# Eight of a pair's twenty probability blocks turned by VectorE, with transfers inside the chip laying them out

## What was changed

For each head, the six blocks below the first column are (1,1), (2,1), (3,1), (2,2), (3,2), (3,3). Those six of both heads of a pair are still turned by TensorE, in three groups of four. The four blocks (i, 0) of each head are turned by VectorE: two `transpose` instructions turn every 32x32 square of `prob` into `blocks`, and sixteen transfers on the sync queue move the squares between partitions into `pt0`, which the value matmuls read. `blocks` is one buffer, `pt0` has two. Before it writes `blocks` again VectorE waits for the transfers of the pair before. The order of the parts changes, and the end of the last row is computed and stored in two halves, without GpSimd's last addition. The diff, cut to its core (blank lines left out):

```diff
@@ -38,13 +38,10 @@
     PT_OFF = [0, 512, 896, 1152]
-    PT_COLS = 1280
-    CHUNKS = [
-        ([(i, 0) for i in range(4)], 0),
-        ([(i, 1) for i in range(1, 4)], 512),
-        ([(2, 2), (3, 2), (3, 3)], 896),
-    ]
+    PT_COLS = 768
+    TURNED = [(h, i, j) for h in range(2) for i, j in ((1, 1), (2, 1), (3, 1), (2, 2), (3, 2), (3, 3))]
+    BLOCKS = 2 * TILES * P
@@ -64,13 +61,11 @@
     ORDER = {
         "pe": [("scores", 1), ("scores", 2), ("scores", 0), ("scores", 3), ("turn", 0), ("turn", 1), ("turn", 2),
-               ("items", 0), ("turn", 3), ("turn", 4), ("turn", 5), ("rows", 1), ("project", 0), ("items", 1),
-               ("rows", 0), ("values", 0)],
-        "act": [("scores", 1), ("turn", 0), ("scores", 2), ("scores", 0), ("turn", 3), ("scores", 3), ("items", 0),
-                ("items", 1), ("rows", 0), ("values", 0)],
-        "dve": [("rows", 0), ("scores", 1), ("scores", 2), ("scores", 0), ("turn", 1), ("turn", 2), ("scores", 3),
-                ("inverse", 0), ("rows", 1), ("turn", 4), ("rows", 3), ("items", 0), ("turn", 5), ("inverse", 1),
-                ("rows", 2)],
+               ("items", 0), ("project", 0), ("rows", 1), ("items", 1), ("values", 0), ("rows", 0)],
+        "act": [("scores", 1), ("scores", 2), ("scores", 0), ("turn", 0), ("items", 0), ("scores", 3), ("items", 1),
+                ("values", 0), ("rows", 0)],
+        "dve": [("rows", 0), ("scores", 1), ("scores", 2), ("scores", 0), ("scores", 3), ("blocks", 0), ("rows", 1),
+                ("inverse", 0), ("items", 0), ("turn", 1), ("turn", 2), ("inverse", 1), ("rows", 2), ("rows", 3)],
         "pool": [("rows", 0), ("split", 0), ("inverse", 0), ("inverse", 1), ("rows", 1)],
     }
@@ -154,7 +149,9 @@
             v_sb = [sb(ctx, f"v_sb{i}", [P, TILES, H // 2 * DH]) for i in range(2)]
             prob = sb(ctx, "prob", [P, 4, P_COLS])
             neg_s = [sb(ctx, f"neg_s{i}", [P, 2, (i + 1) * P]) for i in range(TILES)]
-            pt = [sb(ctx, f"pt{i}", [P, PT_COLS]) for i in range(4)]
+            pt = sb(ctx, "pt", [P, 4 * PT_COLS])
+            pt0 = sb(ctx, "pt0", [P, 2, 4, BLOCKS // 4])
+            blocks = sb(ctx, "blocks", [P, BLOCKS])
             q_sb = [sb(ctx, f"q_sb{i}", [P, S]) for i in range(2)]
             k_sb = [sb(ctx, f"k_sb{i}", [P, S]) for i in range(2)]
             h_f = gated
@@ -255,6 +256,15 @@
         def projected(b, s):
             return (b, s - 2) if s >= 2 else (b - 1, PAIRS + s - 2)
+        def pt_place(s, g):
+            base = 2 * s % 4 * PT_COLS
+            if g == 0:
+                return pt[:, base:base + 512]
+            if g == 1:
+                return pt[:, base + 512:base + 1024]
+            return pt[:, base + 1024:base + 1536]
         def tile_count(b, pair, i, h):
@@ -383,6 +395,23 @@
                 sp.dma_start(bg_sb[:, :, t, :], bg_d.partition_broadcast(P)).then_inc(ld_ffn, 16)
+            def blocks_step(b, s):
+                sp.wait_ge(dve_blocks, b * PAIRS + s + 1)
+                sp.sem_inc(sp_waited, 1)
+                after(sp, pe_pv, b * PAIRS + s - 1)
+                width = BLOCKS // 4
+                for j in range(4):
+                    for i in range(4):
+                        sp.dma_start(pt0[32 * j:32 * j + 32, s % 2, i, :],
+                                     blocks[32 * i:32 * i + 32, j * width:(j + 1) * width]).then_inc(blocks_in, 16)
+            for s in range(PAIRS):
+                blocks_step(0, s)
+            with sp.Fori(1, B) as b:
+                for s in range(PAIRS):
+                    blocks_step(b, s)
             out_v = out.rearrange("b (t p) d -> b p t d", p=P)
             def spread(k, q):
@@ -409,8 +438,13 @@
                     store(0, pb)
             loops(sp, body)
-            store(1, PAIRED - 1)
-            sp.wait_ge(stored, 16 * B)
+            for half in range(2):
+                sp.wait_ge(dve_res, B + half)
+                sp.dma_start(out_v[B - 1, :, 2 * half:2 * half + 2, :],
+                             x_sb[:, (B - 1) * S + half * HALF:(B - 1) * S + (half + 1) * HALF].rearrange("p (t d) -> p t d", d=D)
+                             ).then_inc(stored, 16)
+            sp.wait_ge(stored, 16 * (B + 1))
         @block.tensor
@@ -475,38 +509,45 @@
                     nc.tensor.matmul(ps[bank + h][:, col:col + (i + 1) * P], q_sb[pair % 2][half, tok], k_sb[pair % 2][half, keys],
                                      start=True, stop=True).then_inc(pe_s, 1)
+            def weights_of(pair, h, j):
+                if j == 0:
+                    return pt0[:, pair % 2, :, :].rearrange("p i (h t x) -> p h t i x", h=2, t=TILES)[:, h, :, :, :]
+                start = (2 * pair + h) % 4 * PT_COLS + PT_OFF[j] - S
+                return pt[:, start:start + S - j * P]
             def values(b, s):
                 row, pair = weighted(b, s)
                 if pair % (PAIRS // 2) == 0:
                     after(pe, act_item["v"], nth("v", TILES * (pair * 2 // PAIRS) + TILES - 1, row))
                 if there(b):
-                    after(pe, act_pt, b * H + 2 * s + 2)
+                    after(pe, act_pt, b * PAIRS + s + 1)
                 else:
                     after(pe, act_att, row * PAIRS + pair)
-                after(pe, dve_pt, (row * PAIRS + pair) * 4 + 4)
+                    after(pe, act_pt, row * PAIRS + pair + 1)
+                after(pe, dve_pt, (row * PAIRS + pair) * 2 + 2)
+                after(pe, blocks_in, (row * PAIRS + pair) * 256 + 256)
                 for j in range(TILES):
                     for h in range(2):
                         head = pair * 2 + h
                         v = slice(head % (H // 2) * DH, (head % (H // 2) + 1) * DH)
                         last = nc.tensor.matmul(ps[4][h * DH:(h + 1) * DH, j * P:S], v_sb[head * 2 // H][:, j, v],
-                                                pt[head % 4][:, PT_OFF[j]:PT_OFF[j] + S - j * P],
+                                                weights_of(pair, h, j),
                                                 start=(j == 0), stop=(j == TILES - 1))
                 last.then_inc(pe_pv, 1)
-            def turn(b, u, c):
-                if u % 2 == 0 and c == 0:
-                    after(pe, pool_prob, (b * PAIRS + u // 2) * 2 + 2)
-                    after(pe, act_att, b * PAIRS + u // 2 - 1)
-                elif c == 0:
-                    after(pe, act_pt, b * H + u)
-                elif u % 2:
-                    after(pe, dve_pt, (b * H + u - 1) * 2 + c)
-                elif there(scored(b, u // 2)[0]):
-                    after(pe, dve_min, tile_count(*scored(b, u // 2), 1, c - 1) + 1)
-                for z, (i, j) in enumerate(CHUNKS[c][0]):
+            def turn(b, s, g):
+                if g == 0:
+                    after(pe, pool_prob, (b * PAIRS + s) * 2 + 2)
+                    after(pe, act_att, b * PAIRS + s - 1)
+                elif there(scored(b, s)[0]):
+                    after(pe, dve_min, tile_count(*scored(b, s), 1, g - 1) + 1)
+                else:
+                    after(pe, dve_pt, (b * PAIRS + s) * 2)
+                for z, (h, i, j) in enumerate(TURNED[4 * g:4 * g + 4]):
                     col = P_OFF[i] + j * P
-                    last = nc.tensor.transpose(ps[4 + c][:, z * P:(z + 1) * P], prob[:, u % 4, col:col + P], ident[:, :])
+                    last = nc.tensor.transpose(ps[4 + g][:, z * P:(z + 1) * P], prob[:, (2 * s + h) % 4, col:col + P], ident[:, :])
                 last.then_inc(pe_t, 1)
             def project(b, pair):
@@ -651,8 +692,25 @@
             pe.wait_ge(ld_ffn, 16 * (3 + TILES))
             loops(pe, body)
-            expert(LAST, PAIRED * R - 1)
-            finish(1, PAIRED - 1)
+            n, e, q = LAST, LAST % E, PAIRED * R - 1
+            pe.wait_ge(dve_share, q * UNITS + n - 1)
+            pe.wait_ge(dve_lo, q * (UNITS * FC) + n * FC + FC)
+            for half in range(2):
+                y, cols = ps[5 + half][:, 0:HALF], slice(half * HALF, (half + 1) * HALF)
+                for c in range(FC):
+                    last = nc.tensor.matmul(y, w2_hi[:, e, c, :], hid_hi[n % 2][:, c, cols], start=(c == 0), stop=False)
+                    last = nc.tensor.matmul(y, w2_hi[:, e, c, :], hid_lo[n % 2][:, c, cols], start=False, stop=False)
+                    last = nc.tensor.matmul(y, w2_lo[:, e, c, :], hid_hi[n % 2][:, c, cols], start=False, stop=(c == FC - 1))
+                last.then_inc(pe_y, 1)
+            pe.wait_ge(dve_res, B - 1)
+            for half in range(2):
+                pe.wait_ge(dve_fin, B + half)
+                for t in range(2):
+                    tok = slice((2 * half + t) * P, (2 * half + t + 1) * P)
+                    last = nc.tensor.transpose(ps[7 if half == 0 else 4][:, t * P:(t + 1) * P], fin[1][:, tok], ident[:, :])
+                last.then_inc(pe_fin, 1)
@@ -699,9 +757,9 @@
                 nc.scalar.activation(att[pair % 2][:, :], ps[4][:, :], ACT.Identity,
```

(61 more changed lines are left out.)

## The program it belongs to

```python
def attn(x):                                  # x: 8 x 512 x 128
    q, k, v = (einsum("bpm,hmd->bphd", x, W) + b for W, b in (...))
    logits = einsum("bqhd,bkhd->bhqk", q, k) / sqrt(64)
    logits = where(causal, -1e5, logits)      # key > query is masked
    attn = einsum("bhqk,bkhd->bqhd", softmax(logits), v)
    return einsum("bqhd,hdm->bqm", attn, O_w) + O_b
def ffn(cur):                                 # 4 experts, 4 rounds
    for r in range(4):
        w = top_2_softmax(cur @ Wg[r] + bg[r])
        cur = cur + sum_e(w[e] * (gelu(cur @ W1[e] + b1[e]) @ W2[e] + b2[e]))
    return cur
x = x + ga * attn(layernorm(x) * (1 + ca) + sa)
x = x + gb * ffn(layernorm(x) * (1 + cb) + sb)
```

## The kernel as it stood

| | before |
|---|---|
| time, median of 3 runs (lowest to highest) | 1406.48 us (1406.46 to 1406.63) |
| the profiled execution: its own time, its span | 1406.45 us, 1404.5 us |
| busy over the span: TensorE, VectorE, ScalarE, GpSimd | 98%, 73%, 76%, 47% |
| busy in 200 to 600 us (attention), us of 400 | 399.58, 296.36, 296.13, 255.91 |
| granted TensorE clock in 200 to 600 us | 1.00 |
| chain that ended last: TensorE, VectorE, ScalarE | 91%, 4%, 2% |

### Profiler output for the unedited kernel

The page is one execution under the profiler, slowest core; times in us unless marked ns, Lnnn a source line. Parts: engine busy times, 40 slices in busy tenths (PEclk is TensorE's granted clock), DMA queues, the critical chain, the costliest instruction groups (busy, mean ns, idle before and its releaser), DMA issues.

```text
span 1404.5 us, 27659 instructions
## 1 busy us (share of the span) xinstructions
PE 1372.5 (98%) x7374; PEld 1032.7 (74%) x7374; DVE 1025.4 (73%) x2934; ACT 1067.7 (76%) x2438; POOL 653.6 (47%) x892
## 2 busy tenths in 40 slices
PE   6999999999999999998899999999999999999998
PEld 4666676666666666664688888788888888888886
DVE  5768778686777768674877777777777777777776
ACT  5777777767777777774777888778887887888786
POOL 4666656666666656665433333333323333333332
PEclk9999999999999999999899999999999999999999
DMA  7000000000000000000010102111111101121011
GB/s 192 3 1 2 1 1 0 1 0 1 0 0 1 0 1 0 1 1 1 31 61 31 60 32 69 39 60 53 38 68 38 60 30 60 43 63 61 30 61 46
DMA packets 37923, 43.60 MB, mean 31 GB/s; under 512 B 13717, under 2 KB 19402, under 8 KB 37834
## 3 DMA queue, kind: packets, MB, share of 16 engines
q1 hardware_dynamic: 37690, 42.29, 9.5%
q10 hardware_dynamic: 144, 0.39, 0.1%
HBM read 40.31 MB, written 2.36 MB: 30 GB/s over the span
## 4 chain that ended last, share of the span: by engine, by line
PE 91%; DVE 4%; ACT 2%; issue 1%; POOL 1%; SPq 1%; DMA 0%; DVEq 0%; POOLq 0%; ACTq 0%
PE bank L475 11%; PE bank L509 10%; PE bank L491 9%; PE bank L596 8%; PE bank L613 8%; PE bank L598 8%; PE bank L611 8%; PE bank L612 8%; PE bank L597 8%; PE bank L419 4%; PE bank L421 4%; PE bank L420 4%; DVE norm L863 1%; DVE hid_lo L1017 1%; ACT prob L693 1%
## 5 line engine op out<-in xcount | busy, mean ns | idle before, releaser
L1017 DVE TENSOR_TENSOR hid_lo<-bank,hid_hi 128x512 fp32r<-128x512 f32 x512 | 344.7, 689 | 161.0 <-ACT hid_hi L754 157.0
L749 ACT ACTIVATE bank<-bank,biasT 128x512 f32<-128x512 f32 x512 | 342.5, 669 | 110.1 <-PE bank L598 107.3
L1227 POOL TENSOR_TENSOR cur<-cur,share 128x512 f32<-128x512 f32 x128 | 165.4, 1292 | 487.9 <-DVE share L1025 477.4
L1163 POOL TENSOR_SCALAR prob<-prob,rinv 128x256 f32<-128x256 f32 (+3 forms) x512 | 262.2, 533 | 197.0 <-DVE rinv L845 197.0
L832 DVE CUSTOM_DVE_ANT_0 neg_s<-bank,mask 128x256 f32<-128x256 f32 (+3 forms) x512 | 224.6, 487 | 136.6 <-PE bank L475 131.4
L693 ACT ACTIVATE prob<-neg_s,negmax 128x256 f32<-128x256 f32 (+3 forms) x512 | 282.6, 555 | 38.2 <-DVE negmax L832 38.1
L754 ACT CAST hid_hi<-bank 128x512 fp32r<-128x512 f32 x512 | 295.3, 614 | 0.0
L596 PE MATMUL bank<-cur_hi,w_hi 128*128 128x512 f32 x512 | 202.8, 396 | 4.1 <-DVE hid_lo L1017 3.7
L597 PE MATMUL bank<-cur_lo,w_hi 128*128 128x512 f32 x512 | 200.7, 392 | 0.0
L598 PE MATMUL bank<-cur_hi,w_lo 128*128 128x512 f32 x512 | 200.7, 392 | 0.0
L613 PE MATMUL bank<-hid_hi,w_lo 128*128 128x512 f32 x512 | 199.4, 389 | 0.0
(11 more groups left out here) (137 smaller groups left out, 1950.1 us busy)
## 6 DMA issues: line engine op xcount, KB each, us to landing
cwb<-expert_weights SPq DMA_DIRECT2D x128, 256.0 KB, 3.7
expert_weights<-cwT SPq DMA_DIRECT2D x128, 2.0 KB
out_x<-x_sb SPq DMA_DIRECT2D x8, 256.0 KB, 2.3
w_raw<-in_L_ffn_W SPq DMA_DIRECT2D x1, 1024.0 KB, 12.8
prob<-in_L_attn_Q_w SPq DMA_DIRECT2D x1, 512.0 KB, 5.8
prob<-in_L_attn_K_w SPq DMA_DIRECT2D x1, 512.0 KB, 7.4
prob<-in_L_attn_V_w SPq DMA_DIRECT2D x1, 512.0 KB, 4.2
prob<-in_L_attn_O_w SPq DMA_DIRECT2D x1, 512.0 KB, 6.3
```

The costliest lines, as they stand in the source:

```text
L749: nc.scalar.activation(ps[c][:, :], ps[c][:, :], ACT.Gelu_apprx_tanh, bias=biasT[:, b1:b1 + 1]).then_inc(act_hid, 1)
L1017: nc.vector.tensor_tensor(hid_lo[n % 2][:, c, :], ps[c][:, :], hid_hi[n % 2][:, c, :].bitcast(F32), ALU.subtract).then_inc(dve_lo, 1)
```

## Expected

The prediction took TensorE as the bound in attention, busy 399.6 of 400 us. From 1406.5 us it took 54 for fewer transposes, added 14 for VectorE outlasting TensorE, took 2.5 at the end: 1364 us, range 1350 to 1400.

## Measured

Run time went up by 14.4%.

| | before | after |
|---|---|---|
| time, median (lowest to highest) | 1406.47 us (1405.79 to 1406.63) | 1609.67 us (1607.69 to 1610.55) |
| ratio, 95% interval | | 1.1444 (1.1424 to 1.1464) |
| span of the profiled execution | 1404.5 us | 1608.7 us |
| TensorE busy | 1372.5 us, 98% | 1384.1 us, 86% |
| pace of a pair, first to last of the 64 | 9.90 us | 13.08 us |

The changed kernel is 203 us slower. The pace after is from VectorE's first transpose of the first pair (28.6 us) to that of the 64th (852.7 us), over 63. Before, the same is taken from TensorE's first transpose of the first pair (28.37 us) to that of the last (651.73 us). In the stretch of 200 to 600 us alone it was 10.0 us; the first and the last pairs are shorter. From the last pair's first transpose to the end it takes 756.0 us, and took 752.8 us before. So nearly the whole loss is in the attention stage.

The account below looks back on a forecast made before the run.

Parts of the forecast that it names:

- the ring's issue term: Attention, each pair: sixteen issues on one queue at 0.38 us, 6.1 us of 8.8 us for transposes, issues and landing together.
- TensorE's step: Attention: TensorE's time for one pair after the change, taken as 9.15 us, where a pair took 10.0 us before.
- The landing: Attention, each pair: the time behind the last of sixteen issues before the next transposes can start, taken as 1.3 us.
- The way to a slower kernel: Attention: issues cost 0.44 us and a gap or more, 10.7 us a pair, about 1445 us; slower by over 0.2% had 0.13.
- TensorE's gain: Attention: 8 of a pair's 20 transposes leave TensorE, giving back 0.85 us a pair and 54 us over 64 pairs.
- VectorE's new work: Attention, each pair: two 512-column copies (0.69 us each) and two transposes (0.7 us each) replace four copies; +0.6 us net.
- its charge: Attention, two steps of a row with moments and normalisation: VectorE outlasts TensorE, costing 2 us a row, 14 us in all.
- The tail: End of the kernel: no wait for GpSimd's addition and work in halves, about 2.5 us less.

## Afterwards

### Why the prediction was wrong

The prediction was 1364 us, faster, and the kernel took 1609.67 us. **The main cause:** the sixteen transfers of a pair are issued by one queue, one after the other, and an issue takes 0.59 us and a gap of 0.04 us. There is one buffer of squares, so VectorE may write the next pair's squares only when the last transfer of this pair has landed. This closes a ring of 12.79 us a pair (1.40 us of transposes, 9.42 us of issues, 1.84 us for the last one to land, 0.13 us to wake VectorE), longer than the 10.0 us in which the kernel before did the whole step. With the same bytes in eight transfers the kernel took 1368.97 us, in four 1367.61 us. Both put the squares in wrong places, so they show what the issues cost and are no working form of the change.

**The step that failed is the ring's issue term.** The prediction took 0.38 us an issue, with its gap, and so 6.1 us for sixteen and a ring of 8.8 us, "just within" the 9.15 us that it expected of TensorE's step. An issue with its gap takes 0.634 us, 10.1 us for sixteen, and this term alone is 4 us a pair too low. It had to add nothing to the sum only as long as the ring was shorter than the step. The landing was sized about right: 1.3 us behind the last issue, measured 1.25 us. The figure of 0.38 us went below both batches of four issues in the trace before, 1.75 us and 2.59 us, on the argument that plain copies of 32 rows must be cheaper than table-like ones. The batch with its source in SBUF (`cwT`) had shown it: four issues in 2.59 us, 0.65 us each. All 128 issues of either kind in the kernel before (min/median/max in ns, first and last start us):

```profile
L391 SPq DMA_DIRECT2D expert_weights<-cwT x128: 582/582/751, 682.2 to 1381.5; - x128
L395 SPq DMA_DIRECT2D cwb<-expert_weights x128: 320/432/442, 686.0 to 1384.5; - x128
```

The run that changed the source alone points to the same row: the same sixteen transfers read from DRAM took 0.42 us an issue, and from SBUF 0.59 us. The number of rows (32, 64, 128) made little difference, 0.591 to 0.601 us, and a quarter of the bytes none: 0.591 us an issue and 1603.41 us in all, in a single run.

**The way to a slower kernel was named, and priced too low.** It took issues of 0.44 us and a gap, a ring of 10.7 us and about 1445 us (its own terms, 1406.5 - 2.5 + 64 x 0.7, give 1449 us). The mechanism was the one that happened. With issues of 0.42 us, read from DRAM, the pace was 10.64 us a pair and the kernel took 1458.21 us, close to that price; with the issues that this change really has, 1609.67 us. It deserved more than 0.13: the margin between the ring's 8.8 us and the step's 9.15 us was 4%, and the two batches that could price it lay 15% and 70% above the figure used.

**TensorE's gain was right.** Eight transposes fewer in each of 64 pairs were to give back 54 us. With four transfers TensorE is busy 1319.9 us instead of 1372.5 us, 52.6 us less. In the changed kernel this work is saved too, but TensorE waits for the squares and its busy time even rises to 1384.1 us, for part of its work runs at a lower granted clock (0.92 in 200 to 600 us): its value matmuls alone took 196.0 us in all, against 155.7 us with four transfers.

**VectorE's new work was right in size, and its charge wrong in place.** The transposes take 0.71 and 0.67 us (0.7 estimated) and the copies of 512 columns 0.68 us (0.69 estimated). That the steps with the moments and the normalisation would cost TensorE 14 us did not show: with four transfers it waits 4.6 us for that chain, and 7.9 us once for the first squares. That one wait I had not seen: right behind the loads of the start, the first pair's last transfer landed 14.18 us after its issue, where 2.1 us is the median. The two waits make 12.5 us of the 12.9 us by which TensorE's idle time grew, about the size charged. So it is luck that the time with the ring out of the way, 1367.61 us, is only 4 us from the forecast of 1364 us: the charge had one cause in the prediction and mostly another in the run.

**The tail was right.** From the end of the last expert matmul to the end of the span it is 4.5 us after (1604.20 to 1608.7) and 6.9 us before (1397.63 to 1404.5): 2.4 us less, where 2.5 was forecast.

The pace shows that little else is needed. With two buffers of squares the landing and the transposes leave the ring, the pace falls from 13.08 to 10.44 us a pair and the time to 1453.8 us, ratio to before 1.0348 (1.0326 to 1.0371): the queue's sixteen issues alone are more than the kernel can hide. With eight issues or four the pace is 9.33 and 9.27 us, where the kernel before had 9.90 us by the same measure, and TensorE is busy 395.4 us of the 400 from 200 to 600 us.

### What to carry to other kernels

A transfer costs the queue that issues it a time of its own, here 0.6 us from SBUF to SBUF for anything from 8 to 128 KB, so count the issues of a step and multiply before counting bytes: 0.5 MB a pair was no burden, sixteen instructions were. Where a buffer is handed round between an engine and a queue, add up the whole ring (work, all issues, last landing) and hold it against the step that it must fit in; if that margin is smaller than the spread of the rows that price the ring, the forecast is no surer than a guess between those rows. Price an issue in a batch by the dearest batch of like transfers in the trace, not below its cheapest row.

### What the runs showed of the hardware

An issue on the sync queue from SBUF to SBUF took 0.59 us in the median for 32 rows of 1 KB, 0.591 us for 32 rows of 256 bytes, 0.597 us for 64 rows of 1 KB and 0.601 us for 128 rows of 1 KB. With the source in DRAM it took 0.421 us. The source is not the whole of it: a single store of 128 rows from SBUF to DRAM took 0.42 us in the changed kernel, while the 2 KB transfers from SBUF to DRAM in the expert stage took 0.582 us, and the first issue of these batches of sixteen is shorter (0.51 against 0.59 us from SBUF, 0.31 against 0.42 us from DRAM). What in the issue makes the difference stays open.

The Trainium skill, Perfetto Trace Analysis, section DMA Instruction — HWDGE (DVE, Sync), says that the profiler's window of such an instruction covers the wait for the descriptor generator, its use and the sequencer's semaphore update, and that the moving of the data lies outside it. The trace agrees on the last point: with a quarter of the bytes the window stayed at 0.591 us.

From the start of an issue to its landing it was 1.8 us for 8 KB as for 32 KB, 2.0 us for 64 KB and 2.1 us for 128 KB. The Trainium skill, SBUF — State Buffer, section The DMA setup-cost knee, gives a roughly fixed 2 us for a transfer, mostly waiting for the confirmation of the last byte. These four numbers lie within 0.2 us of it; what the wait is for, no run here shows. In a batch of sixteen only the last transfer adds that latency to the ring (1.84 us), and the issues before it add their full 9.42 us.

The granted TensorE clock was lower after the longer of two idle times. In the changed kernel TensorE stood still for 2.25 us before a pair's value matmuls; these then took 3.60 us at a granted clock of 0.64, a mean of time at 1.2 and at 2.4 GHz. In the next pair, after 0.87 us of idle time, they took 2.37 us at 1.00. This costs next to nothing here, since no TensorE instruction stands in the chain between 28 and 860 us. The two stretches (columns as in the first line):

```profile
core 0: us, PE busy (x) PEld busy (x) DVE busy (x) ACT busy (x) POOL busy (x), PEclk, DMA share, GB/s
401.70:405.20 3.50, 3.50 (x16) 1.43 (x16) 3.43 (x12) 0.00 (x0) 0.00 (x0) 0.64 0.07 18
414.40:416.90 2.50, 2.37 (x16) 1.06 (x16) 2.34 (x5) 0.01 (x1) 0.77 (x2) 1.00 0.00 0
```
